# Causal scores in blocks of 256 tokens, with a carried 256x64 state, in a fused attention and expert kernel

**Trace summary.** The page is one execution under the profiler, slowest core; times in us unless marked ns, Lnnn a source line. Parts: engine busy times, 40 slices in busy tenths (PEclk is TensorE's granted clock), DMA queues, the critical chain, the costliest instruction groups (busy, mean ns, idle before and its releaser), DMA issues.

```text
span 718.8 us, 17896 instructions
## 1 busy us (share of the span) xinstructions
PE 656.8 (91%) x4488; PEld 393.1 (55%) x4488; DVE 596.9 (83%) x1956; ACT 430.0 (60%) x1353; POOL 339.7 (47%) x440
## 2 busy tenths in 40 slices
PE   1683997999999999999999999999999999999796
PEld 0462774455555555655556555555555555555442
DVE  4998888867788888888888888888888888888664
ACT  6971995032666566666656656666655656666653
POOL 2000003923355555555555555555555555555542
PEclk9999998999999999999999999999999999999999
DMA  7100000101435444444444344344444444443333
GB/s 224 79 0 1 0 0 1 36 31 37 101 74 133 105 106 108 112 106 96 96 96 96 96 96 96 96 96 96 96 108 104 105 107 107 103 116 83 68 68 81
DMA packets 61293, 60.38 MB, mean 84 GB/s; under 512 B 21796, under 2 KB 56724, under 8 KB 60756
## 3 DMA queue, kind: packets, MB, share of 16 engines
q1 hardware_dynamic: 58836, 59.34, 34.5%
q10 hardware_dynamic: 2240, 0.73, 0.4%
q0 software_dynamic: 192, 0.01, 0.0%
HBM read 55.18 MB, written 4.89 MB: 84 GB/s over the span
## 4 chain that ended last, share of the span: by engine, by line
PE 60%; DVE 23%; issue 11%; ACT 3%; DVEq 1%; DMA 1%; SPq 0%; POOL 0%; ACTq 0%; POOLq 0%
PE bank L1315 19%; PE bank L1421 9%; PE bank L1411 5%; PE bank L1412 5%; DVE feat_parts L985 5%; PE bank L1374 4%; DVE pick L1038 3%; DVE pick L1028 3%; PE bank L1221 2%; PE bank L1255 2%; DVE top_i L1022 2%; PE bank L1172 2%; PE bank L1210 2%; DVE skill_rows L1056 2%; PE bank L1201 2%
## 5 line engine op out<-in xcount | busy, mean ns | idle before, releaser
L592 ACT ACTIVATE skill_rows<-bank,b1T,w_scale 128x512 f32<-128x512 f32 x256 | 191.0, 772 | 63.5 <-PE bank L1412 62.8
L1315 PE MATMUL bank<-feat_parts 128*128 128x256 f32 (+3 forms) x512 | 161.2, 439 | 1.0 <-DVE feat_parts L963 0.9
L1421 PE MATMUL bank<-skill_rows,w_sb 128*64 128x256 f32 x1024 | 130.0, 386 | 0.0
L449 POOL TENSOR_TENSOR feat_parts<-skill_rows 128x512 f32<-128x512 f32 x62 | 78.8, 1271 | 85.1 <-DVE feat_parts L963 73.2
L1315 PEld LDWEIGHTS bank<-feat_parts 128*128 128x128 f32 x512 | 87.0, 190 | 38.3 <-issue 17.9
L1421 PEld LDWEIGHTS bank<-skill_rows,w_sb 128*64 128x64 f32 x1024 | 69.4, 138 | 43.6 <-issue 14.5
L969 DVE TENSOR_TENSOR feat_parts<-bank,mask_sb 128x128 f32<-128x128 f32 x128 | 37.4, 292 | 42.6 <-PE bank L1315 42.5
L963 DVE TENSOR_TENSOR_SCAN feat_parts<-same,feat_parts 128x512 f32<-128x512 f32 x62 | 72.0, 1200 | 0.0
L1056 DVE SCALAR_TENSOR_TENSOR skill_rows<-bank,b2T,feat_parts 128x256 f32<-128x256 f32 x128 | 54.0, 470 | 6.5 <-PE bank L1421 6.5
L615 ACT ACTIVATE bank<-bank 128x64 f32<-128x64 f32 x128 | 26.7, 221 | 50.9 <-PE bank L1383 50.9
L1056 DVE SCALAR_TENSOR_TENSOR skill_rows<-bank,b2T,skill_rows 128x256 f32<-128x256 f32 x128 | 54.0, 470 | 2.9 <-PE bank L1421 2.9
(11 more groups left out here) (258 smaller groups left out, 1333.9 us busy)
## 6 DMA issues: line engine op xcount, KB each, us to landing
skill_rows<-w_d SPq DMA_DIRECT2D x32, 512.0 KB, 6.4
feat_parts<-w_d SPq DMA_DIRECT2D x32, 512.0 KB, 6.2
same<-factor_d SPq DMA_DIRECT2D x31, 512.0 KB, 5.0
skill_rows<-skill_row_d SPq DMA_DIRECT2D x4, 1024.0 KB, 7.8
out<-o_sb SPq DMA_DIRECT2D x32, 128.0 KB, 4.6
w_sb<-in_L_ffn_W ACTq DMA_DIRECT2D x2, 256.0 KB
w_d<-wT SPq DMA_DIRECT2D x32, 16.0 KB, 1.4
table_k<-table_d SPq DMA_DIRECT2D x9, 2.5 KB
```

The source lines that it names most:

```text
L449: pool.tensor_tensor(half[:, n, :], tm[:, 2 * n, :], tm[:, 2 * n + 1, :], ALU.add).then_inc(po_half, 1)
L592: act.activation(hid[:, e, :], h_bank[e % 2][:, :], ACT.Gelu, bias=b1T[:, e:e + 1], scale=w1_scale[:, e:e + 1]).then_inc(ac_gelu, 1)
L1315: last = pe.matmul(n_bank[sc % 2][:, 0:WIDE[sc]], xs[:, k, sc * P:(sc + 1) * P], xs[:, k, sc * P:S], start=(k == 0), stop=(k == NK - 1))
L1421: last = pe.matmul(z_bank[q % 2][n * D:(n + 1) * D, at:at + S // 2], w2_sb[:, e, :], hid[:, e, n * (S // 2):(n + 1) * (S // 2)], start=Tru ...
```

**Old kernel.**

- time, median of 3 runs: 723.03 us (721.13 to 723.4)
- profiled execution: time: 720.58 us
- profiled execution: span: 718.8 us
- TensorE busy: 656.8 us (91%)
- VectorE busy: 596.9 us (83%)
- ScalarE busy: 430.0 us (60%)
- GpSimd busy: 339.7 us (47%)
- chain that ended last: PE, DVE, issue: 60%, 23%, 11%
- one turn in the steady part, start to start of the same matmul: 400.05 to 417.14 us

**Task.**

```python
x_update = relu(v_prev @ Dx.T)
x_t = 0.97 * x_state + x_update
x_t = x_t / max(sum(abs(x_t)), 1e-12)          # 256 wide
a_star = einsum('bdn,bn->bd', rho, x_t)
y_core = ln(a_star) @ Dy.T
y_t = relu(y_core) * relu(x_t)
v_star = ln(y_t @ E.T)
rho = 0.97 * rho + ln(v_prev)[:, :, None] * x_t[:, None, :]   # 64 x 256
```

**Modification.** The scores are computed only inside two blocks of 256 tokens (256, 128, 256 and 128 columns). For what the second block reads from the first, the two chunks of x of the first block are transposed (`input_rows`, four transposes and one copy of 512 columns), a state of 256x64 is formed from them and `ub` (`state_of`, four matmuls and a copy of 128 columns), and `values` multiplies the state with x of the later chunks. The copies right of the diagonal are two of 128 columns instead of 384, 256 and 128. The two banks of the expert outputs hold the transposed rows and the state for a while, so `expert_out` waits for the two copies. The last score block is moved ahead of the expert layer `hidden(2)`. On ScalarE the squares of the residual move behind `gelu(3)`; on GpSimd `add_halves` and `add_experts` move ahead of `centred`.

```diff
-OFF = [0, 512, 896, 1152]
+SPAN = [2 * P, P, 2 * P, P]
+OFF = [0, 256, 384, 640]
@@ GpSimd, turn
                 if done:
                     add_pairs(i - 4, 1)
+                    add_halves(i - 4)
+                    add_experts(i - 4)
                 if res:
                     centred(i - 1)
-                if done:
-                    add_halves(i - 4)
-                    add_experts(i - 4)
@@ ScalarE
+            def input_rows(b):
+                act.wait_ge(pe_rows, b + 1)
+                wait(act, pe_state, b)
+                act.activation(x_rows[:].rearrange("p c n -> p (c n)"), zA[:, :], ACT.Copy).then_inc(ac_rows, 1)
+
+            def state_copy(b):
+                act.wait_ge(pe_state, b + 1)
+                wait(act, pe_a, b)
+                act.activation(state[:].rearrange("p k d -> p (k d)"), zB[:, 0:NK * D], ACT.Copy).then_inc(ac_state, 1)
@@ ScalarE, turn
                 if att:
-                    off_diagonal(i, 1)
-                if res:
-                    h_square(r)
+                    input_rows(i)
                 if mlp:
                     gelu(k, 1)
+                if att:
+                    off_diagonal(i, 2)
                 if mlp:
                     gelu(k, 2)
                 if att:
-                    off_diagonal(i, 2)
+                    state_copy(i)
                 if mlp:
                     gelu(k, 3)
                 if rt:
                     tanh(t)
+                if res:
+                    h_square(r)
@@ TensorE, scores
                 for k in range(NK):
-                    last = pe.matmul(n_bank[sc % 2][:, 0:WIDE[sc]], xs[:, k, sc * P:(sc + 1) * P],
-                                     xs[:, k, sc * P:S], start=(k == 0), stop=(k == NK - 1))
+                    last = pe.matmul(n_bank[sc % 2][:, 0:SPAN[sc]], xs[:, k, sc * P:(sc + 1) * P],
+                                     xs[:, k, sc * P:sc * P + SPAN[sc]], start=(k == 0), stop=(k == NK - 1))
@@ TensorE, new
+            def input_rows(b):
...
+                wait(pe, dv_tm, NP * (b - 4) + 3 if not isinstance(b, int) or b >= 4 else 0)
+                for c in range(2):
+                    for k in range(NK):
+                        last = pe.transpose(zA[:, c * NS + k * P:c * NS + (k + 1) * P], xs[:, k, c * P:(c + 1) * P],
+                                            ident_f[:])
+                last.then_inc(pe_rows, 1)
+
+            def state_of(b):
...
+                for k in range(NK):
+                    for c in range(2):
+                        last = pe.matmul(zB[:, k * D:(k + 1) * D], x_rows[:, c, k * P:(k + 1) * P], ub[:, c, :],
+                                         start=(c == 0), stop=(c == 1))
+                last.then_inc(pe_state, 1)
@@ TensorE, values
-                two, second = slice(0, 2 * P), slice(P, 2 * P)
-                block(0, 0, two, True, False)
-                block(1, 0, two, True, False)
-                block(0, 1, second, False, False)
-                block(1, 1, two, False, False)
-                block(0, 2, second, False, False)
-                block(1, 2, second, False, True)
-                block(0, 3, second, False, True).then_inc(pe_a, 1)
+                def own(half, sc, later, first, last):
+                    cols = slice(0, P) if sc + later < 2 and half == sc + later else slice(P, 2 * P)
+                    return pe.matmul(az[half * D:(half + 1) * D, cols], ub[:, sc, :],
+                                     pm[:, OFF[sc] + later * P:OFF[sc] + (later + 1) * P], start=first, stop=last)
+
+                def past(half, k, chunk, last):
+                    return pe.matmul(az[half * D:(half + 1) * D, P:2 * P], state[:, k, :],
+                                     xs[:, k, chunk * P:(chunk + 1) * P], start=False, stop=last)
+
+                own(0, 0, 0, True, True)
+                own(1, 0, 1, True, False)
+                own(0, 2, 1, True, False)
+                own(1, 1, 0, False, True)
+                own(0, 3, 0, False, False)
+                own(1, 2, 0, True, False)
+                pe.wait_ge(ac_state, b + 1)
+                past(0, 0, 3, False)
+                past(1, 0, 2, False)
+                past(0, 1, 3, True)
+                past(1, 1, 2, True).then_inc(pe_a, 1)
@@ TensorE, turn
                 if mlp:
                     hidden(k, 0, 1 - side)
                 if att:
+                    input_rows(i)
                     scores(i, 1)
...
                 if att:
                     scores(i, 2)
+                    scores(i, 3)
                 if mlp:
                     hidden(k, 2, 1 - side)
                 if att:
-                    scores(i, 3)
+                    state_of(i)
                 if mlp:
                     hidden(k, 3, 1 - side)
```

More of the change, by code:

```diff
@@ L43 @@
 RSQRT_SEED = float(0x5F3759DF)
-OFF = [0, 512, 896, 1152]
 WIDE = [S - P * sc for sc in range(C)]
-CAUSAL = OFF[-1] + WIDE[-1]
+SPAN = [2 * P, P, 2 * P, P]
+OFF = [0, 256, 384, 640]
+CAUSAL = OFF[-1] + SPAN[-1]
 GROUP = 8
@@ L174, in program @@
         ub = over(same_flat, 2 * S, C, D)
+        x_rows, state = sb("x_rows", [P, 2, NS]), sb("state", [P, NK, D])
         aT, a_sq, ones_d = sb("aT", [P, 2 * P]), sb("a_sq", [P, 2 * P]), sb("ones_d", [P, 2, 2])
@@ L229, in program @@
             sem("pe_xT"), sem("pe_lg"), sem("pe_hid"), sem("pe_zz"), sem("pe_wT2"), sem("pe_fold"))
+        pe_rows, pe_state, ac_rows, ac_state = sem("pe_rows"), sem("pe_state"), sem("ac_rows"), sem("ac_state")
+        w1T_read = sem("w1T_read")
         ac_off, ac_aT, ac_sq, ac_xh, ac_xT = sem("ac_off"), sem("ac_aT"), sem("ac_sq"), sem("ac_xh"), sem("ac_xT")
@@ L564, in off_diagonal @@
                 wait(act, pe_a, b)
-                act.activation(pm[:, OFF[sc] + P:OFF[sc] + WIDE[sc]], n_bank[sc % 2][:, P:WIDE[sc]], ACT.Copy)\
+                act.activation(pm[:, OFF[sc] + P:OFF[sc] + 2 * P], n_bank[sc % 2][:, P:2 * P], ACT.Copy)\
                    .then_inc(ac_off, 1)
+            def input_rows(b):
[6 more added lines that the diff above has]
+                act.activation(state[:].rearrange("p k d -> p (k d)"), zB[:, 0:NK * D], ACT.Copy).then_inc(ac_state, 1)
             def attn_T(b):
@@ L923, in expert_scale @@
                 op(dve.tensor_tensor(w1T[:], w1T_ps, wide(w1_inv[:], D), ALU.mult))
+                dve.nop().then_inc(w1T_read, 1)
             def expert_parts():
@@ L1312, in scores @@
                     pe.wait_ge(dv_diag, C * b + sc - 1)
-                    pe.wait_ge(ac_off, (C - 1) * b + sc - 1)
+                    pe.wait_ge(ac_off, 2 * b + 1)
                 for k in range(NK):
-                    last = pe.matmul(n_bank[sc % 2][:, 0:WIDE[sc]], xs[:, k, sc * P:(sc + 1) * P],
-                                     xs[:, k, sc * P:S], start=(k == 0), stop=(k == NK - 1))
+                    last = pe.matmul(n_bank[sc % 2][:, 0:SPAN[sc]], xs[:, k, sc * P:(sc + 1) * P],
+                                     xs[:, k, sc * P:sc * P + SPAN[sc]], start=(k == 0), stop=(k == NK - 1))
                 last.then_inc(pe_s, 1)
+            def input_rows(b):
+                if isinstance(b, int) and b == 0:
+                    pe.wait_ge(w1T_read, 1)
+                wait(pe, dv_tm, NP * (b - 4) + 3 if not isinstance(b, int) or b >= 4 else 0)
[5 more added lines that the diff above has]
+            def state_of(b):
+                pe.wait_ge(po_ub, b + 1)
+                pe.wait_ge(ac_rows, b + 1)
+                wait(pe, dv_tm, NP * (b - 3) if not isinstance(b, int) or b >= 4 else 0)
+                for k in range(NK):
[3 more added lines that the diff above has]
+                last.then_inc(pe_state, 1)
             def values(b):
@@ L1323, in values @@
                 pe.wait_ge(dv_diag, C * (b + 1))
[L1324 to L1336, removed]
-                two, second = slice(0, 2 * P), slice(P, 2 * P)
-                block(0, 0, two, True, False)
-                block(1, 0, two, True, False)
-                block(0, 1, second, False, False)
-                block(1, 1, two, False, False)
-                block(0, 2, second, False, False)
-                block(1, 2, second, False, True)
-                block(0, 3, second, False, True).then_inc(pe_a, 1)
+                pe.wait_ge(ac_off, 2 * (b + 1))
+                def own(half, sc, later, first, last):
[16 more added lines that the diff above has]
+                past(1, 1, 2, True).then_inc(pe_a, 1)
             def y_core(b):
@@ L1412, in hidden, with expert_out @@
                 pe.matmul(h_bank[e % 2][:, :], w1k[:, 1, e, :], xT[side][:], start=False, stop=True).then_inc(pe_hid, 1)
-            def expert_out(b, q):
+            def expert_out(b, q, turn_now=None):
                 pe.wait_ge(ac_gelu, E * b + 2 * q + 2)
                 wait(pe, dv_tm, NP * b + q - 1)
+                if turn_now is not None:
+                    pe.wait_ge(ac_rows if q == 0 else ac_state, turn_now + 1)
                 for e in range(2 * q, 2 * q + 2):
```

(12 more changed lines are left out.)

**Estimate beforehand.** TensorE was taken to bound the turn almost throughout, VectorE from the last diagonal block to the gate. TensorE's -0.25 us plus most of the 0.44 us gate wait and other gaps gave -0.6 a turn, -19 over 31: 704 us, range 690 to 724.

**Effect.** Change in run time: -3.2%.

| | before | after |
|---|---|---|
| time, median (us) | 722.53 (721.13 to 723.4) | 699.3 (698.65 to 699.85) |
| ratio, 95% interval | | 0.968 (0.9661 to 0.9699) |
| span of the profiled execution | 718.8 | 696.9 |
| TensorE busy | 656.8 | 636.0 |
| VectorE busy | 596.9 | 552.2 |

What follows compares the result with a forecast made beforehand.

Steps and rivals of the forecast that it cites:

- The balance of TensorE: TensorE's work per turn: four score-block differences save 1.6 us, transposes add 0.44, state 0.8, values 0 to 0.3; about -0.25 us.
- The stall that was to go: Update matmuls wait 0.44 us a turn for VectorE's gate; earlier scores and GpSimd addition were to remove most of it.
- the later squares: ScalarE's squares of the residual, moved later: claimed to end before the values, with slack for some 0.3 us more work.
- 31 equal turns: Whole kernel: -0.6 us a turn, taken over 31 turns, gives -19 us.
- The other side: Weight loads pace state and values: state costs 1.3 us, values 0.7 more, turn 0.35 longer, 734 us; slower given 0.16.

**Why the prediction was right in size and partly wrong in its terms.**

Forecast were 704 us (690 to 724) from 723; measured are 699.3 us against 722.5.

- **The main cause is TensorE's smaller work.** Between the first scores and `y_core` TensorE is at work nearly all the time, and there a turn became 0.56 us shorter (9.74 to 9.18), while the stretch from `y_core` to the next scores stayed (7.35 to 7.29). With the new division of the scores alone, all order as before, the kernel took 702.3 us, that is 18.8 us of the gain, at 16.48 us a turn, the same as the full change, and again the first stretch alone was shorter (9.13 and 7.33). About 0.4 us of it is work; 0.2 is a wait for an activation between the score blocks, which is gone in both.
- **The balance of TensorE was mis-sized.** The prediction put it at -0.25 us a turn: -1.6 for the scores, +0.44 for the transposes, +0.8 for the state, and 0 to 0.3 for the values. The transposes measured 0.44 and the state 0.84. The values measured nothing, as 20 instructions with a half weight load ran as fast as 14 did (1.09 us). The scores fell from 4.61 to 2.80 us, 1.81 less; 0.2 of that is the vanished wait for an activation, against 0.1 us of a new wait for their bank, so their work fell by 1.7, the 1.7 that the prediction had read from the rows before it took off 0.1 for short blocks. The work sums to -0.4 us a turn, with the waits to -0.5.
- **The stall that was to go did go, and brought nothing in the turn.** The prediction counted most of the 0.44 us a turn that the update matmuls waited for VectorE's gate. That wait is 0.15 us now, but 0.29 us of waiting for an activation appeared a few instructions later, and the stretch lost 0.06 us in all. The two go together in seven of the kernels: each with a gate wait of 0.15 us has the activation wait of 0.29 as well, and the three with a gate wait of 0.34 to 0.44 don't have it at that place. The timed runs agree: with only the additions moved in the old kernel the wait for the gate fell from 7.5 to 2.6 us in a window of 300 us, the waits for activations rose from 4.5 to 9.4, and the kernel took 719.7 us against 721.0. With the new division alone the wait for the gate stayed at 0.42 us a turn and the turn was as short. This step of the prediction failed: it took a wait that vanishes for time won. Its error and the one above cancel, and that is luck: -0.6 us a turn was forecast, as -0.25 of work and -0.35 of waits; -0.62 was measured, with nearly all of it in TensorE's stretch.
- **What the prediction left out is the end.** It said of the later squares only that they end before the values. They save 3 to 4 us after the last attention: with the squares alone in their old place the kernel took 703.0 us at the same turn, and TensorE waited 2.35 us at one place for activations that stood behind squares that weren't ready. The prediction counted 31 equal turns and left out the three turns without attention. That is most of the difference between 704 and 699.3.
- **The other side did not happen.** If weight loads set the pace of the state and of the values, at 0.16 us for a full and 0.09 for a half one, 734 us was to come. The state's eight instructions took 0.105 us each. Doing them twice cost 28.4 us, 0.89 for each of the 32 turns, so the group lies wholly on the path; doubling their columns instead (128 for 64) cost 1.5 us, 0.05 us a turn for all eight. So their pace is set by the load and hardly by the columns, as this rival said, but a full load costs 0.105 us and not 0.16, which is what the records of the loads suggest (four fill 0.63 us). The 20 instructions with half loads took 0.055 us each and not 0.09. The Trainium skill has the load of P columns at P / 1.2 ns (TensorE: Matmul & The Clock Gate, section LDWEIGHTS), 107 ns for 128; this trace agrees.
- **The three moves in order** bring 11 us in the old kernel (710.0 us) and about 3 us in the new one (699.3 against 702.3). In the changed kernel only the squares show a gain of their own. The additions must move with them: additions last and squares late together took 714.9 us, additions and squares both in their old places 703.0. Why the order is worth more in the old kernel is shown in part: 0.24 of its 0.29 us a turn fell ahead of `y_core`, where the wait for an activation of 0.2 us was; the new kernel doesn't have it with the old order either. That the state's 0.84 us there gives ScalarE the time is argued, and no run shows it.

**What to carry to other kernels.**

Cut a turn at two or three fixed instructions and compare the stretches: that shows where a gain lies before any wait is summed, and that a wait which vanished may have come back a few instructions later. When an engine's instructions are reordered, look at the iterations without the main part too: here one move was worth 3 to 4 us there and nothing in the steady turns. And move the operations of a chain over several engines together: a late producer (the squares) in front of work that doesn't need it (the additions) held GpSimd's whole queue for 4.4 us a turn.

**What the runs showed of the hardware.**

- A small VectorE operation took as long as the GpSimd operation beside it: 128x4 elements 1.28 us beside an addition of 1.27 us, and 0.17 us when that addition was moved; the next small operation in its way (128x32) then took 1.20 instead of 0.19 us. It also goes the other way: beside VectorE's scans GpSimd's product took 1.53 instead of 0.61 us, and the scans 3.10 instead of 2.41. The Trainium skill says that while GpSimd reads the SBUF, a VectorE operation with two inputs there, or one in a two-port mode, and the GpSimd one exclude each other, and that the second to be issued is blocked until the first ends (SBUF — State Buffer, section "Summary: rules for kernel authors"). The 1.20 us operation, with two such inputs, agrees; whether the 1.28 us one, with a single input, ran in a two-port mode no run here shows.
- A float32 matmul is two instructions here, each with its weight load. With 512 columns one took 0.43 us from start to start, with 128 columns 0.11 us, and with 64 columns still 0.105 us when its weights were 128 columns wide; doubling these 64 columns made it 0.111. With weights of 64 columns, put in turn into the two halves of the output, 20 instructions of 128 columns took 1.09 us, 0.055 each: half of what one with 128-column weights takes.
